# Half a key product between the weighing and the scores, and the value sums ahead of the key remainders

### What is the reference?

```python
q = (query @ Wq.T).reshape(B, L, H, D) * scale
k = (key @ Wk.T).reshape(B, -1, H, D)
v = (value @ Wv.T).reshape(B, -1, H, D)
scores = jax.nn.sigmoid(jnp.einsum('blhd,bshd->bhls', q, k))
o = jnp.einsum('bhls,bshd->blhd', scores, v).reshape(B, L, E)
return o @ Wo.T
```

### What was edited?

`k_product` and `v_product` can do one half (r = 0 or 1) of their 12 matmuls. Behind the three long stretches of weighing in a turn, the first half of the next key product is done, then scores, then its second half: in odd chunks keys 1 around pair 0 and keys 6 around unit 11 (the scores came first before), in even chunks keys 3 around unit 6, with unit 7 left to come behind values 3 (before: keys 3, values 3, then the pair of 6 and 7). On VectorE the remainder of a key quadrant (`k_rest`) comes behind the value sum instead of ahead of it, and in even chunks two pieces of the scan move from product 5 to product 6. The first and the last chunks keep their order.

```diff
--- before.py
+++ after.py
@@ -587,9 +587,13 @@
                         dve.wait_ge(hi_moved[3], m * MOVED)
                         dve.wait_ge(lo_moved[3], m * MOVED)
                     nc.vector.tensor_copy(kr_hi[:, at, :, :], to).then_inc(k_hi, 1)
-                    dve.wait_ge(k_hi, m * 3 + (i - 4))
-                    nc.vector.tensor_tensor(kr_lo[:, at, :, :], to, f32(kr_hi[:, at, :, :]),
-                                            ALU.subtract).then_inc(k_lo, 1)
+
+            def k_rest(m, i):
+
+                q = SUMS[i][1]
+                to, at = kc[:, K_PART[q], :, :], q % 2
+                dve.wait_ge(k_hi, m * 3 + (i - 4))
+                nc.vector.tensor_tensor(kr_lo[:, at, :, :], to, f32(kr_hi[:, at, :, :]), ALU.subtract).then_inc(k_lo, 1)
 
             def v_summed(m, par, i):
                 add, q = SUMS[i]
@@ -650,11 +654,13 @@
                 k_first_rest(m)
                 combos = {4: (1, 2, 3)} if first else {5: (1, 2, 3)} if par == 1 else {3: (1, 2), 4: (3,)}
                 pieces = ({6: ((c, 0), (c, 1))} if par == 1 else
-                          {2: ((c - 1, 2), (c - 1, 3)), 5: ((c, 0), (c, 1)), 7: ((c, 2), (c, 3))})
+                          {2: ((c - 1, 2), (c - 1, 3)), 6: ((c, 0), (c, 1)), 7: ((c, 2), (c, 3))})
                 for i in range(2, 8):
                     if i > 2:
                         k_summed(m, i)
                         v_summed(m, 1 - par, i)
+                    if i >= 5:
+                        k_rest(m, i)
                     if split_next:
                         for n in combos.get(i, ()):
                             x_combo(c + 2, n)
@@ -707,8 +713,11 @@
             TERMS = ((0, 0), (1, 0), (0, 1))
             FRESH = (1, 3, 6)
 
-            def k_product(m, i, first=False):
-                if i == 1 and first:
+            def k_product(m, i, first=False, rows=(0, 1)):
+
+                if rows[0] == 1:
+                    pass
+                elif i == 1 and first:
                     pe.wait_ge(k_lo, 3)
                 elif i == 1:
                     pe.wait_ge(k_sum, (m - 1) * 5)
@@ -718,18 +727,22 @@
                     pe.wait_ge(k11_lo, m + 1)
                 elif i > 3:
                     pe.wait_ge(k_sum, (m - 1) * 5 + (i - 3))
-                n = 0
-                for r in range(2):
+                for r in rows:
+                    n = 0
                     for a, b in TERMS:
                         for k in range(2):
                             last = nc.tensor.matmul(k2[:, r, :], wk[i - 1][:, k, a, r * P:(r + 1) * P],
-                                                    xc[:, i - 1, k, b, :], start=i in FRESH and n == 0, stop=n == 11,
-                                                    skip_group_check=True)
+                                                    xc[:, i - 1, k, b, :], start=i in FRESH and r == 0 and n == 0,
+                                                    stop=r == 1 and n == 5, skip_group_check=True)
                             n += 1
-                last.then_inc(k_made, 1)
-
-            def v_product(m, i, first=False):
-                if i == 1 and first:
+                if rows[-1] == 1:
+                    last.then_inc(k_made, 1)
+
+            def v_product(m, i, first=False, rows=(0, 1)):
+
+                if rows[0] == 1:
+                    pass
+                elif i == 1 and first:
                     pe.wait_ge(v0_saved, 4)
                 elif i == 1:
                     pe.wait_ge(v_sum, (m - 1) * 5)
@@ -739,15 +752,16 @@
                     pe.wait_ge(v11_saved, m)
                 elif i > 3:
                     pe.wait_ge(v_sum, (m - 1) * 5 + (i - 3))
-                n = 0
-                for r in range(2):
+                for r in rows:
+                    n = 0
                     for a, b in TERMS:
                         for k in range(2):
                             last = nc.tensor.matmul(v2[:, r, :], xc[:, i - 1, k, b, r * P:(r + 1) * P],
-                                                    wv_c[i - 1][:, k, a, :], start=i in FRESH and n == 0, stop=n == 11,
-                                                    skip_group_check=True)
+                                                    wv_c[i - 1][:, k, a, :], start=i in FRESH and r == 0 and n == 0,
+                                                    stop=r == 1 and n == 5, skip_group_check=True)
                             n += 1
-                last.then_inc(v_made, 1)
+                if rows[-1] == 1:
+                    last.then_inc(v_made, 1)
 
             def scores(c, n, order, free):
                 t, g = order[n]
@@ -861,54 +875,113 @@
                     unit(2 * p)
                     unit(2 * p + 1)
 
-                def keys(i):
-                    pe.wait_ge(x_ready, c * 7 + i)
-                    k_product(m, i, first)
-
-                if not k_next:
+                def keys(i, rows=(0, 1)):
+                    if rows[0] == 0:
+                        pe.wait_ge(x_ready, c * 7 + i)
+                    k_product(m, i, first, rows)
+
+                def values(i, rows=(0, 1)):
+                    v_product(m, i, first, rows)
+
+                def keys_around(i, scored, n):
+
+                    keys(i, (0,))
+                    scored(n)
+                    keys(i, (1,))
+
+                def weighing():
+
                     pair(0)
                     for p in range(2 * TC):
                         if p + 1 < 2 * TC:
                             pair(p + 1)
                         weigh(c, par, (2 * p, 2 * p + 1), order)
-                    return
-                alone = first or not split_next
-                pair(0)
-                keys(1)
-                v_product(m, 1, first)
-                pair(1)
-                keys(2)
-                v_product(m, 2)
-                pair(2)
-                if not alone and par == 0:
+
...
+                def odd():
+                    keys_around(1, pair, 0)
+                    values(1)
+                    pair(1)
+                    keys(2)
+                    values(2)
+                    pair(2)
+                    keys(3)
+                    values(3)
+                    pair(3)
+                    keys(4)
+                    values(4)
+                    pair(4)
+                    keys(5)
+                    values(5)
+                    unit(10)
+                    weigh(c, 1, range(11), order)
+                    keys_around(6, unit, 11)
+                    values(6)
+                    pair(6)
+                    keys(7)
+                    pair(7)
+                    values(7)
+
+                def even():
+                    pair(0)
+                    keys(1)
+                    values(1)
+                    pair(1)
+                    keys(2)
+                    values(2)
+                    pair(2)
                     weigh(c - 1, 1, range(11, N), order)
                     weigh(c, 0, range(6), order)
-                keys(3)
-                v_product(m, 3)
-                pair(3)
-                keys(4)
-                v_product(m, 4)
-                if alone:
-                    weigh(c, par, range(8), order, first)
-                pair(4)
-                keys(5)
-                v_product(m, 5)
-                if not alone and par == 1:
-                    unit(10)
-                    weigh(c, 1, range(11), order)
-                    unit(11)
+                    keys_around(3, unit, 6)
+                    values(3)
+                    unit(7)
+                    keys(4)
+                    values(4)
+                    pair(4)
+                    keys(5)
+                    values(5)
+                    pair(5)
+                    keys(6)
+                    values(6)
+                    pair(6)
+                    keys(7)
+                    pair(7)
+                    values(7)
+                    weigh(c, 0, range(6, N), order)
+
+                if not k_next:
+                    weighing()
+                elif first or not split_next:
+                    alone()
+                elif par == 1:
+                    odd()
                 else:
-                    pair(5)
-                keys(6)
-                v_product(m, 6)
-                pair(6)
-                keys(7)
-                pair(7)
-                v_product(m, 7)
-                if alone:
-                    weigh(c, par, range(8, N), order, first)
-                elif par == 0:
-                    weigh(c, 0, range(6, N), order)
+                    even()
 
             chunks(pe, one)
             pe.wait_ge(wo_loaded, 16)
```

More of the change, by code:

```diff
@@ L873, in one, with alone @@
                         weigh(c, par, (2 * p, 2 * p + 1), order)
-                    return
-                alone = first or not split_next
-                pair(0)
-                keys(1)
-                v_product(m, 1, first)
-                pair(1)
-                keys(2)
```

(28 more changed lines are left out.)

### Where does the old version spend its time?

The page is one execution under the profiler, slowest core; times in us unless marked ns, Lnnn a source line. Parts: engine busy times, 40 slices in busy tenths (PEclk is TensorE's granted clock), DMA queues, the critical chain, the costliest instruction groups (busy, mean ns, idle before and its releaser), DMA issues. The chain is left out here.

```text
span 1929.0 us, 50816 instructions
## 1 busy us (share of the span) xinstructions
PE 1913.6 (99%) x19361; PEld 1717.1 (89%) x19362; DVE 1211.8 (63%) x2113; ACT 1014.3 (53%) x1132; POOL 4.3 (0%) x16
## 2 busy tenths in 40 slices
PE   9999999999999999999999999999999999999999
PEld 7989999998899999989899999988999999857998
DVE  7566776767667676766767667676676766336322
ACT  5545555555545555454455555555455554544764
POOL 0000000000000000000000000000000000000000
PEclk9999999999999999999999999999999999999999
DMA  7556555665655656565565656656556564454774
GB/s 210 150 155 168 140 153 156 158 158 145 168 145 148 166 140 166 139 161 149 156 166 138 154 155 158 156 150 167 145 146 165 144 164 105 106 214 168 278 276 162
DMA packets 128395, 310.92 MB, mean 161 GB/s; under 512 B 33888, under 2 KB 33888, under 8 KB 109664
## 3 DMA queue, kind: packets, MB, share of 16 engines
q1 hardware_dynamic: 95952, 214.10, 43.9%
q10 hardware_dynamic: 32400, 96.22, 15.2%
HBM read 153.95 MB, written 0.52 MB: 80 GB/s over the span
## 5 line engine op out<-in xcount | busy, mean ns | idle before, releaser
L376 ACT ACTIVATE probs<-sc 128x1024 f32<-128x1024 f32 x784 | 769.4, 1025 | 719.4 <-PE sc L761 577.9
L725 PE MATMUL kp<-x_combos,weights_r 128*128 128x256 f32 x4032 | 519.9, 278 | 0.0
L746 PE MATMUL vp<-more_weights,x_combos 128*128 128x256 f32 x4032 | 518.5, 277 | 0.0
L725 PEld LDWEIGHTS kp<-x_combos,weights_r 128*128 128x128 f32 x4032 | 487.1, 188 | 9.5 <-issue 9.5
L746 PEld LDWEIGHTS vp<-more_weights,x_combos 128*128 128x128 f32 x4032 | 488.2, 188 | 0.0
L761 PE MATMUL sc<-rows_r,k_stack_r 96*128 96x256 f32 x3136 | 438.3, 281 | 0.8 <-ACT probs L376 0.8
L761 PEld LDWEIGHTS sc<-rows_r,k_stack_r 96*128 96x128 f32 x3136 | 394.2, 188 | 24.6 <-issue 21.8
L576 DVE TENSOR_TENSOR parts<-parts,kp 128x512 f32<-128x512 f32 x240 | 164.4, 685 | 321.6 <-PE kp L725 320.7
L781 PE MATMUL acc<-probs,v 128*32 128x256 f32 x6272 | 355.2, 380 | 0.0
L781 PEld LDWEIGHTS acc<-probs,v 128*32 128x32 f32 x6272 | 195.5, 110 | 131.6 <-ACT probs L376 0.4
L513 DVE TENSOR_TENSOR x_combos<-ctx_raw,x_combos 128x512 fp32r<-128x512 f32 x240 | 166.2, 692 | 8.2
(11 more groups left out here) (159 smaller groups left out, 858.9 us busy)
## 6 DMA issues: line engine op xcount, KB each, us to landing
k_stack_r<-k_rows_hi SPq DMA_DIRECT2D x784, 64.0 KB, 2.4
k_stack_r<-k_rows_lo SPq DMA_DIRECT2D x784, 64.0 KB, 2.5
k_stack_r<-k_stack_r SPq DMA_DIRECT2D x196, 256.0 KB, 3.0
ctx_raw<-ctxT_dram ACTq DMA_DIRECT2D x47, 1024.0 KB, 6.4
weights<-w_all_dram ACTq DMA_DIRECT2D x176, 256.0 KB, 3.4
w_raw<-w_all_dram SPq DMA_DIRECT2D x44, 1024.0 KB, 4.7
weights<-wqk_dram SPq DMA_DIRECT2D x2, 1024.0 KB, 10.2
probs<-wkT_dram SPq DMA_DIRECT2D x2, 512.0 KB, 5.3
```

The costliest lines, as they stand in the source:

```text
L376: nc.scalar.activation(probs[:, place(par, n), :], sc[g % 2][:], ACT.Sigmoid).then_inc(probs_ready, 1)
L725: last = nc.tensor.matmul(k2[:, r, :], wk[i - 1][:, k, a, r * P:(r + 1) * P], xc[:, i - 1, k, b, :], start=i in FRESH and n == 0, stop=n = ...
L746: last = nc.tensor.matmul(v2[:, r, :], xc[:, i - 1, k, b, r * P:(r + 1) * P], wv_c[i - 1][:, k, a, :], start=i in FRESH and n == 0, stop=n ...
```

### What were the times without the change?

| | |
|---|---|
| median of 3 runs | 1930.45 us |
| the profiled execution | 1930.82 us |
| its span | 1929.0 us |
| granted TensorE clock | 0.999 |
| TensorE matmul, busy | 1913.6 us (99%) |
| TensorE weight load, busy | 1717.1 us (89%) |
| VectorE, busy | 1211.8 us (63%) |
| ScalarE, busy | 1014.3 us (53%) |
| weight loads of scores idle ahead of them, put to "issue" | 21.8 us, 53 times |
| weight loads of keys idle ahead of them, put to "issue" | 9.5 us, 23 times |

### Did it help?

The kernel needs nearly the same time, 0.32% less.

| | before | after |
|---|---|---|
| runs timed together, us | 1926.55, 1926.85, 1930.45, 1930.69, 1930.90 | 1920.88, 1921.20, 1921.23, 1921.70, 1926.67 |
| median | 1930.45 us | 1921.23 us |
| span of the profiled execution | 1929.0 us | 1920.0 us |
| TensorE matmul, busy | 1913.6 us | 1904.0 us |
| VectorE, busy | 1211.8 us | 1201.2 us |

The ratio is 0.9968 (95% interval 0.9953 to 0.9983), which by itself reads as 0.32% faster. The ten times do not scatter around one value. They stand in two groups, in either kernel: near 1926.7 and 1930.7 us before, near 1921.3 and at 1926.67 us after. The medians come from the upper group of before and the lower group of after. Group against group the difference is 5.4 us (1926.70 against 1921.25) or 4.0 us (1930.68 against 1926.67), and between the medians it is 9.2 us.

The account below looks back on a forecast made before the run. TensorE, busy for 99% of the span, was taken to bound the loop. Seam costs of up to 2.6 us and about 1 us back at value product 6 summed to -1 to +2.6 us: 1930.5 us, range 1925 to 1936.

Parts of the forecast that it names:

- forecast to be worth nearly nothing: Whole kernel: terms sum to between -1 and +2.6 us, most likely near nothing; within 0.2% given 0.52.
- The matmul count is the same and the loop has no visible wait: TensorE in the loop: busy 99% of the span, no matmul removed or added, so gains only at three seams a turn.
- The cost of a seam: Behind a weighing: 0.10 us scores first, 0.16 us key product first; at two changed seams 2.6 us slower at the most.
- the middle seam stay as it was: Even chunk's middle seam: it began with a key product before too, so nothing changes there.
- Cutting key products may cost a refill at each cut: Cut key products, strongest way to slower: 0.42 x 22 turns = 9 us, 1939.7 us; slower by over 0.2% given 0.23.
- VectorE has the sum for value product 6 of the even chunk ready 0.16 us ahead of it: Value sum 5 to value product 6: unit 7 takes about 0.46 us of slack, the earlier sum returns about 0.7 us.
- What this narrow release cost: Value product 6 waiting for its sum: at most about 0.05 us a turn, some 1 us, comes back.
- The median of before stands for the kernel: Whole kernel: one time of 1930.5 us was predicted, range 1925 to 1936; the prediction names no groups of times.

### Why the prediction missed

The kernel was forecast at 1930.5 us, between 1925 and 1936; it took 1921.23 us against 1930.45. These 9.2 us between the medians have two parts.

The change itself is worth about 4 us. For 256 columns TensorE's matmuls follow each other at either 113.3 or 117.7 ns, at the same full clock. Behind a weighing (80 or 88 records of 32 output rows) they run at the slow pace. Scores directly behind the weighing stay slow in every turn of the odd chunk's seam and in 8 of 20 at the even chunk's end, and so do the two products behind them; scores behind a key product come to the quick pace, and if a key product is next, it and the values behind it are quick. The new order gets there with half a key product. A turn of the loop falls from 68.27 to 68.09 us, by 175 ns: 60, 53 and 16 ns at the three seams, and 46 ns at value product 6 of the even chunk, whose sum now is ready early. 0.175 x 22 turns = 3.9 us; 3.6 us were left when the last weighing began, and runs of the same group differ by 3.9 to 5.4 us.

The larger part, over 5 us, is chance. The MLP's matmuls, which the change does not touch, run at one of the two paces, almost always from the entry to the end, worth 165.83 - 160.15 = 5.7 us between the two profiled executions. The five times of before are in the slow group three times and those of after once, so the medians lie 9.2 us apart. When the kernel after was run ten more times, its median was 1926.74 us, against 1930.54 us for before. 1926.74 us lies inside the forecast range, and so does the one upper run of the first five, 1926.67 us. That the kernel landed outside is this chance; that the change was forecast to be worth nearly nothing is an error of mechanism.

**The matmul count is the same and the loop has no visible wait: right.** TensorE is 99% busy in both, and the granted clock is 1.00.

**The cost of a seam (the place where a weighing ends) is the time to the next group's start, 0.10 us for scores first and 0.16 us for keys first, so the new order may cost up to 2.6 us: wrong, and this is the step that failed.** A seam also sets the pace of what follows, up to 24 product matmuls at 4.4 ns more, a term that the forecast had at nothing. At the odd chunk's seam scores, keys 6 and values 6 took 922.24 - 918.83 = 3.41 us before. After, the same 28 matmuls take 920.20 - 916.87 = 3.33 us. Counted from weighing to weighing, the odd chunk's stretch gains 60 ns a turn, the even chunk's first 99 (53 at the seam, 46 at value product 6) and its second 16. The seam with scores first that I read, at the end of the even chunk, was a quick one. Against such a turn the new order does cost 36 ns (0.06 us was forecast), but in 8 of 20 turns of before the same seam leaves both products slow, and there it gains 94 ns. At the odd chunk's seam, where 60 ns more were forecast too, every turn of before was slow. Nor did the middle seam stay as it was, as the forecast had it: it gains 53 ns.

**Cutting key products may cost a refill at each cut, 9 us in all: wrong.** The second half of a cut product runs at 114.7 ns a matmul, and the four scores between at 116; both means take in a first distance of 120 to 122 ns. With the cut taken out of two of the three seams the kernel was 7.0 us slower (1928.2 against 1921.2 us). The value product then stands directly behind scores and runs at 118 ns; that and the slow half of the keys are about half of the loss, and for the rest, a slow pair of scores with both products behind it, no run shows the cause.

**VectorE has the sum for value product 6 of the even chunk ready 0.16 us ahead of it; score unit 7, now behind values 3, would use that up, and the earlier value sum gives it back: right in its mechanism, with two sizes off.** With TensorE's new order and VectorE's old one, value product 6 took 1.53 us in each of 21 even chunks, and the middle stretch 176 ns more than after the change; the kernel gained nothing (ratio 1.0002, 0.9988 to 1.0017). But the weight load of that product started only 0.05 us behind the sum, so nearly nothing of the 0.16 us was free. And unit 7 moved the sum nearer to its product by about 0.11 us (from 0.16 to 0.05 us) where 0.46 us were forecast. The distance after the change is 0.77 us. What this narrow release cost was put at 0.05 us a turn, and it measured 0.046 us. With VectorE's new order alone the kernel didn't gain either (1.0009, 0.9995 to 1.0023), since the seam at the even chunk's end then was slow in all 20 turns instead of 8.

**The median of before stands for the kernel: wrong.** Three runs, two at 1930.5 to 1930.7 and one at 1926.85 us, were two groups. The range had to hold a change of the group, from the upper to the lower one, over 4 us by itself.

What stays open is why there are two paces. The trace gives starts and modelled ends of matmuls; in the MLP, at either pace, nearly every weight load starts 2 to 5 ns behind the matmul before it and takes 187 to 192 ns. The Trainium skill, "TensorE: Matmul & The Clock Gate", section "Back-to-back issue gap", says that the spacing of a stream of weight loads and matmuls is set by both; its 262 cycles for a matmul of 256 columns are the gap of the matmul alone, at 2.4 GHz an estimate of 109 ns. The traces here show 113.3 and 117.7 ns, and in the loop which of the two is settled by what ran before. Nor do the runs say what settles the MLP's pace at its entry, or whether the entry could be made quick on purpose: 8 matmuls of 96 rows in the middle of the layer didn't do it. 32 records of 32 output rows there were followed once by the slow pace and once by the quick one.

### What carries over to other kernels?

Where TensorE is busy all the time, measure the distance from start to start in groups of the same form, and compare it along the kernel: a few per cent between equal groups with no wait can be a pace that the order of the work sets. In this loop it was moved by putting a short piece of the right form in between. Change the order of one engine together with the slack of the one that feeds it: here each half by itself gained nothing. Look at the single times before a median is believed; if they stand in two groups, compare group with group, and find the stage in which the groups differ.

### What did the runs show of the hardware that was not expected?

- Matmuls of 128 or 96 rows by 256 columns of 4-byte data, each with its own weight load, start 113.3 or 117.7 ns apart at a granted clock of 1.00 (2.4 GHz). In the MLP a stretch kept its pace over 1276 matmuls.
- A key product directly behind 80 or 88 records of 32 output rows was slow in every turn of every kernel here; the first distance behind the weighings was 220 to 229 ns, and the weight load there was idle for 0.41 us.
- A value product whose sum was late, with a first distance of 221 to 228 ns, ran at 118 ns to its end in each of 21 turns; with the sum 0.77 us ahead it ran at 113.4 ns.
- A value product directly behind scores was slow in every turn of every kernel here; a key product behind scores was quick once the scores were.
- The MLP, the same code in every kernel but for the matmuls added in two of them, is quick in some executions and slow in others, 160.15 against 165.83 us.
